# Output and attention projections as single 32-bit matmuls in place of three 16-bit ones

### What is the reference?

```python
x = x + xattn(ctx, layernorm(x), mask, Wq, Wk, Wv, Wo, rel_bias)   # 16 heads of 16, 256 keys
x = x + attn(layernorm(x), norm_g, norm_b, Wq, Wkv, q_scale, k_scale, null_kv, Wout)
x = x + ffn(layernorm(x), wi, bi, wo, bo, lora_A, lora_B, gate_w, gate_b)

# xattn: q = x @ Wq.T; k, v = ctx @ Wk.T, ctx @ Wv.T; softmax(q k + bias, mask) v @ Wo.T
# attn:  xn = layernorm(x) * norm_g + norm_b
q = xn @ Wq                                   # 256 -> 1024: 16 heads of 64
k, v = split(x @ Wkv)                         # 256 -> 2 x 1024
k, v = concat(null_k, k), concat(null_v, v)   # two null keys for each head
out = softmax(causal(l2norm(q) * q_scale @ (l2norm(k) * k_scale).T * 8 + alibi)) @ v
return out @ Wout                             # 1024 -> 256
# ffn: top 2 of 8 experts, each relu(x @ wi.T + bi + lora_e(x)) @ wo.T + bo, weighted
```

### What was edited?

`wo`, `a_wq`, `a_wk`, `a_wv`, `a_wo` and `f_wo` are kept whole in 32 bits and loaded straight into their place, with no step that splits them; so are the activations `oT`, `aT`, `a_nT`, `aoT` and the hidden layer, for which the low-half tile of before (`hT`) now serves as the second buffer. Each `mm3` of these projections is one 32-bit `mm`. The steps that made the halves are gone: `split_hi`, `split_lo` of pieces 3 to 7 and 11, `x_merge`, `a_split_turned`, `f_split_hid`, and the second part of `a_copy_turned`. The output of the self-attention's second product is copied in one pass, its first half by ScalarE and its second by VectorE. The first feed-forward matrix, the expert matrices and the gate stay split. The order of steps on all five engines is new. `a_q` and `a_v` change as `a_k` does; `copy_raw` and `copy_v` lose their scale.

```diff
-    a_turn_kq.0.1.0 x_out.1 a_turn_kq.0.1.1 a_turn.1.0 a_scores.0.0 a_scores.0.1 a_turn.1.1 a_k.1.0 a_k.1.1
-    x_scores.2.0 a_q.1.0 a_q.1.1 x_scores.2.1 a_turn_probs.0.0 x_turn_probs.2.0 a_turn_probs.0.1 x_scores.2.2
-    a_turn_nulls.0 a_v.1.0 a_pv.0 x_turn_probs.2.1 x_scores.2.3 a_v.1.1 a_out.0 x_turn.3 x_scores.2.4
+    x_v.2.1 a_turn_kq.0.1.1 a_turn.1.0 a_scores.0.0 a_turn.1.1 a_k.1.0 a_scores.0.1 a_k.1.1 a_q.1.0 x_scores.2.0
+    a_q.1.1 a_turn_probs.0.0 a_v.1.0 x_scores.2.1 a_v.1.1 a_turn_probs.0.1 x_scores.2.2 x_turn_probs.2.0
+    a_turn_nulls.0 x_k.3.0 a_pv.0 x_turn_probs.2.1 x_turn.3 x_scores.2.3 a_out.0 x_turn_probs.2.2 x_scores.2.4
...
-wo = split("wo", [P, KD, D])
-a_wq, a_wk, a_wv = (split(n, [P, KD, INNER]) for n in ("a_wq", "a_wk", "a_wv"))
-a_wo = split("a_wo", [P, APAIRS, D])
-f_wi, f_wo = split("f_wi", [P, KD, FF]), split("f_wo", [P, FC, D])
+wo, a_wo = sb("wo", [P, KD, D]), sb("a_wo", [P, APAIRS, D])
+a_wq, a_wk, a_wv = (sb(n, [P, KD, INNER]) for n in ("a_wq", "a_wk", "a_wv"))
+f_wi, f_wo = split("f_wi", [P, KD, FF]), sb("f_wo", [P, FC, D])
...
-o_sum = o_all[:, :, :, 0, :]
-oT = split("oT", [P, KD, BU, TQ])
+oT = sb("oT", [P, KD, BU, TQ])
...
-aT = split("aT", [P, KD, P])
-a_nT, anT = sb("a_nT", [P, KD, P]), split("anT", [P, KD, P])
+aT = sb("aT", [P, KD, P])
+a_nT = sb("a_nT", [P, KD, P])
...
+hid = [f_h[:], hT[:].rearrange("p k c t -> p (k c t)").bitcast(F32).rearrange("p (c t) -> p c t", c=FC)]
...
-WHOLE = (0, 1, 2,)
+WHOLE = (0, 1, 2, 3, 4, 5, 6, 7,)
...
+    def load_f_wo():
+        sp.dma_start(f_wo[:], io["f_woT"].rearrange("(c p) n -> p c n", p=P)).then_inc(sem["f_wo_loaded"], 16)
...
     def null_project():
-        pe.wait_ge(sem["split_lo"], lo_done(8))
-        pe.wait_ge(sem["nv_split"], 2)
+        pe.wait_ge(sem["staged7"], 16)
+        pe.wait_ge(sem["nv_split"], 1)
         pe.wait_ge(sem["sel_dve"], 6)
         for c in range(APAIRS):
-            last = mm3(ps_a[1][:, 0:D], lambda k: hT[:, k, c, :], lambda k: a_wo[:, k, c, :],
-                       c == 0, c == APAIRS - 1)
+            last = mm(ps_a[1][:, 0:D], null_vr[:, c], a_wo[:, c, :], start=(c == 0), stop=(c == APAIRS - 1))
         last.then_inc(sem["set_pe"], 1)
...
     def x_out(u):
-        pe.wait_ge(sem["merged"], at("merged", u, 2))
+        pe.wait_ge(sem["summed"], at("summed", u, 1))
         if u == 0:
-            pe.wait_ge(sem["split_lo"], lo_done(4))
+            pe.wait_ge(sem["staged3"], 16)
         for g in range(KD):
-            last = mm3(ps_o[:, 0:D], lambda k: oT[:, k, g].rearrange("p b q -> p (b q)"),
-                       lambda k: wo[:, k, g, :], g == 0, g == KD - 1)
+            last = mm(ps_o[:, 0:D], oT[:, g].rearrange("p b q -> p (b q)"), wo[:, g, :],
+                      start=(g == 0), stop=(g == KD - 1))
         last.then_inc(sem["xo_done"], 1)
...
-            last = mm3(ps_proj(u, "k", n)[:], lambda k: aT[:, k, c, :],
-                       lambda k: a_wk[:, k, c, n * 512:(n + 1) * 512], c == 0, c == KD - 1)
+            last = mm(ps_proj(u, "k", n)[:], aT[:, c, :], a_wk[:, c, n * 512:(n + 1) * 512],
+                      start=(c == 0), stop=(c == KD - 1))
...
     def a_out(u):
-        pe.wait_ge(sem["apv_copied"], at("apv_copied", u, 2))
+        pe.wait_ge(sem["apv_act"], at("apv_act", u, 1))
+        pe.wait_ge(sem["apv_dve"], at("apv_dve", u, 1))
         for c in range(APAIRS):
-            mm3(ps_a[1][:, 0:D], lambda k: aoT[:, k, c, :], lambda k: a_wo[:, k, c, :], c == 0, False)
+            mm(ps_a[1][:, 0:D], aoT[:, c, :], a_wo[:, c, :], start=(c == 0), stop=False)
...
     def f_y(u):
         if u < LAST:
-            pe.wait_ge(sem["hid_split"], at("hid_split", u, 2))
+            pe.wait_ge(sem["hid_ready"], at("hid_ready", u, 2))
         else:
             pe.wait_ge(sem["weights_copied"], at("weights_copied", LAST, 1))
         if u == 0:
-            pe.wait_ge(sem["pool_split"], POOL_SPLIT[11])
+            pe.wait_ge(sem["f_wo_loaded"], 16)
         for c in range(FC):
             if u == LAST and c % 4 == 0:
-                pe.wait_ge(sem["hid_split"], at("hid_split", u, c // 4 + 1))
-            last = mm3(ps_y(u)[:, 0:D], lambda k: hT[:, k, c, :], lambda k: f_wo[:, k, c, :],
-                       c == 0, c == FC - 1)
+                pe.wait_ge(sem["hid_ready"], at("hid_ready", u, c // 4 + 1))
+            last = mm(ps_y(u)[:, 0:D], hid[u % 2][:, c, :], f_wo[:, c, :], start=(c == 0), stop=(c == FC - 1))
         last.then_inc(sem["y_done"], 1)
...
-    def x_merge(u):
-        act.wait_ge(sem["summed"], at("summed", u, 1))
-        go(oT[:, 0].rearrange("p g b q -> p (g b) q"), o_sum.rearrange("p g b q -> p (g b) q"),
-           ACT.Copy).then_inc(sem["merged"], 1)
...
-            act.wait_ge(sem["a_turned_copied"], at("a_turned_copied", u, 1))
-            go(anT[:, 0].rearrange("p c t -> p (c t)"), a_nT[:].rearrange("p c t -> p (c t)"), ACT.Copy)\
-                .then_inc(sem["an_split"], 1)
...
-        go(aoT[:, 0, 4 * n:4 * n + 4, :].rearrange("p c t -> p (c t)"), ps_a[n][:], ACT.Copy)\
-            .then_inc(sem["apv_hi"], 1)
+        go(aoT[:, 4 * n:4 * n + 4, :].rearrange("p c t -> p (c t)"), ps_a[n][:], ACT.Copy, scale=UP)\
+            .then_inc(sem["apv_act"], 1)
...
-        go(f_h[:, 4 * n:4 * n + 4, :].rearrange("p c t -> p (c t)"), ps_h(u, n)[:], ACT.Relu)\
+        go(hid[u % 2][:, 4 * n:4 * n + 4, :].rearrange("p c t -> p (c t)"), ps_h(u, n)[:], ACT.Relu)\
             .then_inc(sem["relu_done"], 1)
-    def f_split_hid(u, n):
-        act.wait_ge(sem["hid_ready"], at("hid_ready", u, n + 1))
-        go(hT[:, 0, 4 * n:4 * n + 4, :].rearrange("p c t -> p (c t)"),
-           f_h[:, 4 * n:4 * n + 4, :].rearrange("p c t -> p (c t)"), ACT.Copy, scale=DOWN)\
-            .then_inc(sem["hid_hi"], 1)
...
-        tt(halves[0], halves[0], halves[1], ALU.add).then_inc(sem["summed"], 1)
-    def x_merge(u):
-        dve.wait_ge(sem["merged"], at("merged", u, 1))
-        rest(oT[:, 1].rearrange("p g b q -> p (g b) q"), o_sum.rearrange("p g b q -> p (g b) q"), oT[:, 0].rearrange("p g b q -> p (g b) q")).then_inc(sem["merged"], 1)
...
-    def a_split_turned(u, n):
-        if n == 0:
-            dve.wait_ge(sem["ax_split"], at("ax_split", u, 1))
-            rest(aT[:, 1].rearrange("p c t -> p (c t)"), ps_p[0][:, 0:2 * P],
-                 aT[:, 0].rearrange("p c t -> p (c t)")).then_inc(sem["ax_split"], 1)
-        else:
-            dve.wait_ge(sem["an_split"], at("an_split", u, 1))
-            rest(anT[:, 1], a_nT[:], anT[:, 0]).then_inc(sem["an_split"], 1)
...
-    def a_split_pv(u, n):
-        dve.wait_ge(sem["apv_hi"], at("apv_hi", u, n + 1))
-        hi, lo = (aoT[:, k, 4 * n:4 * n + 4, :].rearrange("p c t -> p (c t)") for k in range(2))
-        rest(lo, ps_a[n][:], hi).then_inc(sem["apv_copied"], 1)
+    def a_copy_pv(u, n):
+        dve.wait_ge(sem["apv_done"], at("apv_done", u, 1))
+        ts(aoT[:, 4 * n:4 * n + 4, :].rearrange("p c t -> p (c t)"), ps_a[n][:], UP, None, ALU.mult)\
+            .then_inc(sem["apv_dve"], 1)
...
-    def f_split_hid(u, n):
-        dve.wait_ge(sem["hid_hi"], at("hid_hi", u, n + 1))
-        c = slice(4 * n, 4 * n + 4)
-        stt(hT[:, 1, c, :], f_h[:, c, :], DOWN, hT[:, 0, c, :], ALU.mult, ALU.subtract)\
-            .then_inc(sem["hid_split"], 1)
```

More of the change, by code:

```diff
@@ L92 @@
-    f_second.2.0 a_turn_probs.3.0 a_turn_probs.3.1 a_turn_nulls.3 f_first.2.1 a_pv.3 keep_warm.4 f_second.2.1
+    setup_table x_k.0.0 x_turn.0 x_k.0.1 x_q.0 x_v.0.0 x_sel_q.0 x_sel_k.0 x_sel_k.1 x_sel_q.1 x_sel_k.2
+    x_sel_k.3 x_scores.0.0 x_sel_q.2 x_sel_k.4 x_v.0.1 x_scores.0.1 x_sel_k.5 x_sel_q.3 x_turn_probs.0.0
+    x_sel_k.6 x_scores.0.2 x_sel_k.7 warm_up x_turn.1 x_turn_probs.0.1 x_scores.0.3 x_q.1 x_turn_probs.0.2
+    x_scores.0.4 x_k.1.0 x_turn_probs.0.3 x_scores.0.5 x_k.1.1 x_turn_probs.0.4 x_pv.0.0 x_scores.0.6
@@ new lines @@
+    x_scores.2.6 x_k.3.1 a_turn_kq.1.0.1 x_scores.2.7 a_turn_kq.1.1.0 x_turn_probs.2.5 x_pv.2.1 a_turn_kq.1.1.1
+    x_turn_probs.2.6 x_pv.2.2 x_v.3.1 f_turn_z.0 a_scores.1.0 x_turn_inv.2 x_turn_probs.2.7 f_first.0.0
+    x_spread_inv.2 x_pv.2.3 f_second.0.0 x_scores.3.0 a_scores.1.1 x_out.2 x_scores.3.1 x_turn_probs.3.0
+    f_first.0.1 a_turn.2.0 x_scores.3.2 x_turn_probs.3.1 f_second.0.1 x_scores.3.3 a_turn.2.1 a_k.2.0
+    x_scores.3.4 x_turn_probs.3.2 a_k.2.1 a_turn_probs.1.0 a_q.2.0 a_turn_probs.1.1 a_turn_nulls.1 a_q.2.1
@@ new lines @@
+    a_pv.1 x_scores.3.5 x_pv.3.0 x_turn_probs.3.3 a_out.1 x_turn_probs.3.4 x_scores.3.6 f_y.0 x_turn_probs.3.5
+    x_scores.3.7 x_pv.3.1 a_turn_kq.2.0.0 x_turn_probs.3.6 f_turn.1 a_v.2.0 f_z.1 a_turn_kq.2.0.1
+    a_turn_kq.2.1.0 x_turn_inv.3 x_turn_probs.3.7 x_pv.3.2 a_turn_kq.2.1.1 x_pv.3.3 x_spread_inv.3 a_v.2.1
+    f_turn_z.1 a_scores.2.0 x_out.3 f_first.1.0 a_scores.2.1 a_turn.3.0 f_second.1.0 a_k.3.0 a_k.3.1
+    a_turn_probs.2.0 a_turn.3.1 f_first.1.1 a_turn_probs.2.1 a_q.3.0 a_turn_nulls.2 f_second.1.1 a_pv.2 a_q.3.1
@@ new lines @@
```

(87 more changed lines are left out.)

207 lines of the change are left out of this document (66 added, 141 removed).

### What does the profiler show before the change?

The page is one execution under the profiler, slowest core; times in us unless marked ns, Lnnn a source line. Parts: engine busy times, 40 slices in busy tenths (PEclk is TensorE's granted clock), DMA queues, the critical chain, the costliest instruction groups (busy, mean ns, idle before and its releaser), DMA issues.

```text
span 244.9 us, 5590 instructions; the slowest of 8 cores (240.9 to 244.9 us)
## 1 busy us (share of the span) xinstructions
PE 210.6 (86%) x2185; PEld 142.6 (58%) x2185; DVE 170.0 (69%) x459; ACT 147.0 (60%) x367; POOL 81.7 (33%) x99
## 2 busy tenths in 40 slices
PE   0795987857769994899999999999989989898798
PEld 0263354634434663456778786676766765776475
DVE  0256667784466487879888994999897879655532
ACT  2074979833979843489877679965559534440130
POOL 5202041001899982529530021770115920101000
PEclk9999799988999999599999999999999999999999
DMA  5899994489205358000029100000000000000000
GB/s 118 227 196 249 322 241 146 136 217 344 105 3 168 127 154 196 7 3 0 10 91 210 60 0 4 4 0 25 3 0 3 0 25 0 3 3 21 0 3 21
DMA packets 14154, 21.10 MB, mean 86 GB/s; under 512 B 1024, under 2 KB 10928, under 8 KB 14128
## 3 DMA queue, kind: packets, MB, share of 16 engines
q1 hardware_dynamic: 14128, 20.74, 30.8%
HBM read 16.79 MB, written 2.90 MB: 80 GB/s over the span
## 4 chain that ended last, share of the span: by engine, by line
PE 41%; DVE 22%; ACT 16%; issue 5%; POOL 5%; DVEq 0%
ACT S L1110 5%; PE ps_p L649 4%; POOL a_len L1722 3%; PE ps_t L763 3%; PE ps_f L592 3%; PE ps_f L594 2%; PE ps_f L593 2%; PE ps_p L592 2%; PE ps_p L594 2%; PE ps_p L593 2%; ACT pT L1126 2%; DVE S L1386 2%; DVE a_raw L1470 2%; DVE a_len L1463 2%; PE ps_a L592 1%
## 5 line engine op out<-in xcount | busy, mean ns | idle before, releaser
L1110 ACT ACTIVATE S<-S,x_nmx 128x256 f32<-128x256 f32 x64 | 32.2, 505 | 7.6 <-DVE x_nmx L1386 7.4
L1386 DVE CUSTOM_DVE_ANT_0 S<-ps_s,bias 128x256 f32<-128x256 f32 x64 | 25.4, 419 | 16.0 <-PE ps_s L747 10.0
L1722 POOL TENSOR_TENSOR a_len<-a_len,half 128x8 f32<-128x8 f32 x16 | 27.7, 1732 | 1.3
L1695 POOL TENSOR_SCALAR a_rs<-a_mv 128x1 f32<-128x1 f32 x8 | 2.1, 268 | 65.6 <-DVE a_mv L1327 65.6
L763 PE MATMUL ps_t<-ident,S 128*128 128x128 f32 x128 | 20.0, 279 | 4.6 <-ACT pT L1126 3.0
L1126 ACT ACTIVATE pT<-ps_t 128x512 f32<-128x512 f32 x32 | 18.9, 592 | 3.1 <-PE ps_t L763 2.3
L763 PEld LDWEIGHTS ps_t<-ident,S 128*128 128x128 f32 x128 | 14.1, 140 | 9.6 <-ACT S L1110 6.3
L649 PE MATMUL ps_p<-ctxT,wk 128*128 128x512 f32 x32 | 17.1, 661 | 2.0 <-DMA ctxT<-in_ctxT 1.7
L661 PE MATMUL ps_p<-wv,ctxT 128*128 128x256 f32 x64 | 15.3, 384 | 0.0
L747 PE MATMUL ps_s<-kst,qst 128*128 128x256 f16 x64 | 12.5, 278 | 3.0 <-DVE x_nmx L1386 2.1
L615 PE MATMUL ps_o<-qT 128*128 128x512 f16 x56 | 13.4, 379 | 0.0
(11 more groups left out here) (308 smaller groups left out, 644.8 us busy)
## 6 DMA issues: line engine op xcount, KB each, us to landing
ctxT<-in_ctxT SPq DMA_DIRECT2D x4, 512.0 KB, 7.8
k_hbm<-kT SPq DMA_DIRECT2D x3, 512.0 KB, 3.3
kst<-k_hbm SPq DMA_DIRECT2D x3, 512.0 KB, 6.1
kst<-negm SPq DMA_DIRECT2D x4, 256.0 KB, 6.1
bias<-table SPq DMA_DIRECT2D x4, 256.0 KB, 7.9
a_work<-in_a_wq SPq DMA_DIRECT2D x1, 1024.0 KB, 11.1
f_wo<-in_a_wkv SPq DMA_DIRECT2D x1, 1024.0 KB, 13.7
f_wi<-in_a_wkv SPq DMA_DIRECT2D x1, 1024.0 KB, 18.2
```

Source lines behind the costliest of these rows:

```text
L1110: go(S[:, t % S_BUFS, :], S[:, t % S_BUFS, :], ACT.Exp, bias=x_nmx[:, t:t + 1], scale=-1.0, accum_out=x_sum[:, t:t + 1]).then_inc(sem["exp ...
L1386: nc.vector.tensor_tensor_reduce(out=S[:, t % S_BUFS, :], in0=ps_s[:, t % 2 * TK:(t % 2 + 1) * TK], in1=bias[:, pair, :], scale=-1.0, scal ...
L1722: tt(ln, ln, half[:, 0:8], ALU.pow).then_inc(sem["a_len"], 1)
```

### How fast was the old version?

| what | value |
|---|---|
| time, median of 3 runs | 246.6 us |
| the profiled execution's own time | 246.65 us |
| span of its slowest core, the one shown | 244.9 us |
| busy in the span: PE, DVE, ACT, POOL | 210.6, 170.0, 147.0, 81.7 us |
| chain that ended last: PE, DVE, ACT, issue, POOL | 41%, 22%, 16%, 5%, 5% |
| 97 to 135 us: PE, DVE, ACT busy of 38.00 | 36.48, 32.60, 28.47 us; granted clock 0.91 |
| 135 to 175 us: PE, DVE, ACT busy of 40.00 | 38.60, 34.67, 30.45 us; granted clock 1.00 |
| 175 to 245 us: PE, DVE, ACT busy of 70.00 | 63.63, 46.21, 27.36 us; granted clock 1.00 |
| start, 0 to 30 us: PE, DVE, ACT busy | 19.81, 12.72, 13.66 us |

### What happened to the run time?

The kernel now needs 2.6% less time.

The changed kernel takes 240.49 us (median; 239.75 to 240.5) beside 246.57 us of the kernel before: a ratio of 0.9742, 95% interval 0.9713 to 0.977. It is faster by 2.6%, 6.1 us. One run of the kernel before took 270.2 us in a slower state of the chip; it is left out.

A forecast was written before the change was run, and what follows sets the result against it. TensorE was taken to bind from 97 us, VectorE as much from 135 to 175 us, dependences at start and end. 246.6 - 5 + 1.5 - 1 - 1.5 = 240.6 us, plus 1 us for swallowed gains: 241.5 us predicted, 236 to 248.

The forecast's parts named there:

- The signs of the parts: Time won before 97 us, lost from 97 to 135 us, won from 135 to 175 us and in the last unit.
- the price of a matmul: At 256 columns, a 32-bit matmul takes 0.43 us against 0.33 us for a 16-bit triple; 17 us added in all.
- 5 us won before 97 us: At the start, weight splits leave the chain, freeing about 8 us of ScalarE and 9 us of VectorE: 5 us won.
- 1.5 us lost, 1 us won, 1.5 us won: Net changes forecast for 97 to 135 us, 135 to 175 us and the last unit, in that order.
- The relief: Splits leaving VectorE and ScalarE: some 4 us off the chain from 135 to 175 us, 4 us in the last unit.
- a second limit: From 135 to 175 us VectorE was said to bind as much as TensorE.
- The charge: Dearer matmuls after 97 us: 3.5 us to 135 us, about 3 us to 175 us, some 2.5 us in the last unit.
- about 2 come back: From 97 to 135 us, about 2 of 3.5 us added return if TensorE's clock does not fall to half again.
- The strongest way to the other side: TensorE full from 97 us; 12 us added there outweigh 5 us at the start: about 254 us; slower by over 2%: 0.12.

### Why the time was right, and where the sum behind it was wrong

The time was forecast as 241.5 us, between 236 and 248, and is 240.49 us. The signs of the parts and the price of a matmul were right, the sum behind the time was not: it won 5 us at the start and 1 us behind it, and the kernel won 11.9 us and lost 5.7. That these errors offset each other is luck.

**Main cause.** The gain is made at the start, by an order of loads and steps that the whole weights allow. At a point where TensorE has the same steps behind it in both kernels (the first turning of the second unit's self-attention input) the kernel after is at 84.63 us and the kernel before at 96.56. Within the new lists of the engines two things make this lead. One is the work taken from ScalarE and VectorE: with the five weight splits put back on top of early loads the kernel took 253.8 us and not 248.15 us. The other is the new place of the loads: with the four large weights asked for together early, as before, and nothing else changed, the kernel took 248.15 us and not 240.49 us, for TensorE then waited 6.73 us for the second unit's keys, whose fetch was issued at 46.4 us and not at 39.2 us. With both undone that point lies at 96.90 us. Against these 13.3 us stands the dearer arithmetic: with a quarter of the columns of the changed matmuls left out, which makes each cost about what its triple cost, the kernel took 232.55 us, so the price is 7.9 us. The three make -5.4 us of the measured -6.1; the splits of activations and the other shifts of order were not measured alone.

Neither part stands without the new lists of the engines. With the new arithmetic, the old lists and the old loads, the cores whose clock stayed at 0.96 to 0.98 took 249.75 us (median), those of the kernel before 242.15: the arithmetic alone, in the old order, lost some 7 us. With three of the large weights loaded late in the old lists the kernel took 262.05 us, for the old list of VectorE stood 8.01 us at a small load behind them. From 249.75 us to the 236.8 us of the cores of the kernel after (median) are some 13 us of order and loads together; how they divide depends on which is changed first.

**The start: "5 us won before 97 us".** The splits were sized well (5.6 us measured). What failed is the term itself: it held only the splits, and left out the list of loads, which was in the change under "new order". Whole loads don't need a lead for splitting, so they can stand behind transfers that are wanted sooner; in the new lists that was worth another 7.7 us. Whether the old arithmetic could have used later loads was not tried.

**The middle and the end: "1.5 us lost, 1 us won, 1.5 us won".** Together a gain of 1 us was forecast after 97 us; 3.5 us were lost up to the last unit's residual and 2.3 us behind it. Two terms were mis-sized. The relief was set against the matmuls one for one: up to that residual it was credited with 4 us and the clock with 2, but with a quarter of the columns left out, that is with the price taken out, this stretch took 78.5 us and the kernel before 78.0, so nothing of it arrived. The row of 34.67 busy us of VectorE in 40 was read as a second limit, but TensorE had 38.60, and it took the whole chain over (41% before, 71% after). In the last unit the relief was credited with 4 us, 2 of them from no row, and 2.2 arrived, while the price was put at 2.5 us and was 4.5. The charge was also counted short: behind 97 us the trace of the kernel before has 36 triples of 512 columns and 68 of 256, at 0.10 us for 256 columns 14 us, and the sum holds 9. That hardly shows in the time, for only 7.4 us of the price arrived there.

**The clock: "about 2 come back".** This was right in kind: the kernel before ran at 0.50 of the clock around 98 to 104 us, behind idle gaps of 1.77, 0.58 and 0.99 us of TensorE; the kernel after has no such gaps there and runs at 1.00. The size was not measured alone, and no gain of this stretch was left for it to show in.

**The strongest way to the other side** was that TensorE is full after 97 us and gives back 12 us. It was right as a mechanism and half as large as feared (5.7 us, 7.4 of price), and it met a start that won 12 us and not 5.

### What carries over to other kernels?

When a change removes preparation from weights, read the list of loads again: a load that needs no lead time can stand behind transfers that the next unit wants, and here, with engine lists that fit, that was worth more than the removed work itself (7.7 and 5.6 us). Where one engine is busy for nine tenths and more of a stretch, give little for relief of its neighbours, and price what is added to it in full unless a run shows less; here half arrived. An order of steps, a list of loads and an arithmetic are one fit: moving the loads back alone cost 7.7 us here, and the new arithmetic in the old order lost some 7 us against the kernel before, so judge a change of arithmetic only with an order made for it. Read the granted clock of every core before believing an experiment: the same kernel showed 276.47 us where 0.81 held on the slowest core, and 247 to 254 us on the cores that were spared.

### What did the hardware show unexpectedly?

TensorE's granted clock has a third value beside 0.50 and 1.00: 0.81. With the new arithmetic in the old order it was seen on all eight cores of the profiled execution (their means were 0.864 to 0.879), on the slowest one for nearly 160 us; for some 2 to 14 us it was seen in five other kernels. 0.81 is 13/16. The Trainium skill, "TensorE: Matmul & The Clock Gate", Part 1, has such a state: a peak-current limiter that takes a whole die to 13/16 once three cores of it run dense matmuls, and holds it while the load lasts. The value agrees with the rows; the rest is not what these runs show. The kernel after runs matmuls on eight cores, TensorE 93% busy, and stays at 1.00 from 52 us on. And the long 0.81 came to pairs of cores: in one execution cores 0 and 1 kept a mean of 0.97 to 0.98 (251.4 and 249.0 us), while cores 2 and 3 of the same die had 0.87 and 0.88 (272.9 and 272.0 us). The kernel before had it too, on one pair in each of two of seven executions: 258 us beside 240 to 245 us, so it costs some 16 us there.

What sets 0.81 off stays open. By the cores' mean clocks (0.86 to 0.88) the new arithmetic in the old order had it in 20 of 32 readings (eight cores, four executions), the kernel before, on the same chip, in 4 of 56; the short stretches at 0.81 were seen on two other chips, the long one in these comparison runs only on this one. In the profiled long case it followed a stretch at 0.50 (53 to 62 us), but the kernel before falls to 0.50 at 98 to 104 us with no 0.81 behind it, and in three other kernels 0.81 came at 156 to 177 us with no fall just before it.

The DMA queue showed how a small load suffers from large ones ahead of it: with 4 MB of weights asked for at once the next issue in the queue took 10.12 us, and in another run a load of 128 KB behind such weights landed after 19.83 us.
